# A fused attention and feed-forward kernel: one more tile between convolution and first product, bias matmuls in row groups, w2 turned by DMA

### Which function is being tuned?

```python
# heads of 8 rows; causal convolution over the last axis (512)
kv = einsum('bhil,bhjl->bijhl', k, v)                # k = v = ctx
y = causal_conv(kv, ssm_kernel) + kv * D
x = x + einsum('bijhl,bhil->bjhl', y, layernorm(x))  # q = layernorm(x)

def bit_linear(x, w, b):
    x = x / rms(x) * dim ** -0.5
    scale = 127.0 / max(abs(x), axis=-1)
    x_q = clip(round(x * scale), -128, 127) / scale
    return x_q @ (sign(w) * mean(abs(w))).T + b      # mean over the whole of w

h = gelu(bit_linear(layernorm(x), w1, b1))
out = x + bit_linear(h, w2, b2)
```

### What was edited?

- The pipeline gets one more stage: in iteration t TensorE convolves tile t, does the attention transpose of tile t-1, the first product of tile t-2, and the second product of tile t-3. The drain then holds two first products and three second products, and iteration 0 and 1 hold no first product.
- The bias rows and factors stand four times, in four groups of 32 rows. Each bias matmul reads 32 rows in place of 128, and those of the four chunks of a tile follow one another, into four different PSUM banks (two of them `ps_y` banks).
- w1 is turned on TensorE as before. All eight pairs of w2 are signed in place in their staging buffer and turned by DMA transposes straight into `w2s`. The means of w1 and w2 are computed apart.
- There are 13 staging buffers in place of 4 (nine new). ScalarE sums 13 of the pairs and VectorE 3 (before: 10 and 6).
- The order of work of every engine is rearranged for this.

```diff
+        GROUP = P // NCH
+        bias_rows = sb("bias_rows", [P, L], BF16)
...
-        w_stage = [y_out_both[:].rearrange("p a b -> p (a b)"),
-                   gq_t[:].rearrange("p a b -> p (a b)").bitcast(F32),
-                   g[:, 0:2 * L], g[:, 2 * L:4 * L]]
-        STAGES = len(w_stage)
         W_PAIRS = INNER // (2 * P)
+        TURNED = W_PAIRS
+        stages = [y_out_both[:].rearrange("p a b -> p (a b)"),
+                  gq_t[:].rearrange("p a b -> p (a b)").bitcast(F32),
+                  g[:, 0:2 * L], g[:, 2 * L:4 * L]] + [sb(f"w_stage{i}", [P, 2 * L])[:] for i in range(9)]
+        stage_of = [0, 1, 2, 3, 4, 5, 0, 1, 6, 7, 8, 4, 9, 10, 11, 12]
+        w_stage = [stages[i] for i in stage_of]
         w_sign = [gq[:, 0:2 * L], gq[:, 2 * L:4 * L], x1[1][:].bitcast(BF16), x1_b2[1][:].bitcast(BF16)]
         SIGNS = len(w_sign)
+        abs_dump = sb("abs_dump", [P, 2 * L], BF16)
+        summed_by_vector = [0, 1, 2]
+        summed_by_scalar = [3, 4, 5, 6, 7, 8, 9, 10, 11, 12, 13, 14, 15]
...
-            iteration(0, 0, True, True, False, False)
-            iteration(0, 1, True, True, True, False)
-            iteration(1, 0, True, True, True, True)
+            iteration(0, 0, True, False, False, False)
+            iteration(0, 1, True, True, False, False)
+            iteration(1, 0, True, True, True, False)
             iteration(1, 1, True, True, True, True)
...
+        def first_bank(p, n):
+            return ps_f[(p + n) % 2][:] if n < 2 else ps_y[n]
...
+            def turn_w2(pairs):
+                for k in pairs:
+                    at, block = k % 2 * 8, (k - W_PAIRS) // 2
+                    sp.wait_ge(w2_signed, k - TURNED + 1)
+                    sp.dma_start_transpose(w2s[:, at:at + 8, block * P:(block + 1) * P],
+                                           w_stage[k][:, 0:L].bitcast(BF16)).then_inc(w2_turned, 16)
...
+            for n in range(NCH):
+                whole = b1_dram[0]
+                src = bass.AP(tensor=whole.tensor, offset=whole.offset + n * L, ap=[[0, 3], [INNER, 3], [1, L]])
+                sp.dma_start(bias_rows[n * GROUP:n * GROUP + 9, :], src).then_inc(bias_in, 16)
...
+                        if not (isinstance(j, int) and t < 3):
+                            pe.wait_ge(g_ready, NCH * (t - 2))
...
-            def first_product(j, p, others, after_output, chunks=range(NCH)):
+            def multiply_tokens(xq_t, bank, n, start, stop):
+                for kb in range(LB):
+                    last = nc.tensor.matmul(bank, xq_t[:, kb, :], w1s[:, kb, n * L:(n + 1) * L],
+                                            start=(start and kb == 0), stop=(stop and kb == LB - 1))
+                if stop:
+                    last.then_inc(first_ready, 1)
+            def add_bias(xq_t, bank, n, start):
+                rows = slice(n * GROUP, (n + 1) * GROUP)
+                last = nc.tensor.matmul(bank, xq_t[rows, LB, :], bias_rows[rows, :], start=start, stop=not start)
+                if not start:
+                    last.then_inc(first_ready, 1)
+            def first_product(j, p, others, after_output):
                 t = 2 * j + p
                 pe.wait_ge(xq_t_ready, t + 1)
-                for n in chunks:
-                    bank = ps_f[(p + n) % 2]
-                    if n == 0 and others:
-                        pe.wait_ge(g_ready, NCH * t)
-                    if n == 1 and after_output:
-                        pe.wait_ge(y_ready, t - 1)
-                    if n >= 2:
-                        pe.wait_ge(g_ready, NCH * t + n - 1)
-                    for kb in range(LB):
-                        nc.tensor.matmul(bank[:], xq_t[:, kb, :], w1s[:, kb, n * L:(n + 1) * L],
-                                         start=(kb == 0), stop=False)
-                    if n == 0:
-                        pe.wait_ge(factors_t_ready, t + 1)
-                    nc.tensor.matmul(bank[:], xq_t[:, LB, :], bias_rows[:, n * L:(n + 1) * L],
-                                     start=False, stop=True).then_inc(first_ready, 1)
+                if others:
+                    pe.wait_ge(g_ready, NCH * (t - 1) + 2)
+                multiply_tokens(xq_t, first_bank(p, 0), 0, True, False)
+                pe.wait_ge(factors_t_ready, t + 1)
+                if after_output:
+                    pe.wait_ge(y_ready, t - 1)
+                pe.wait_ge(z_ready, LB * (t + 2) + 3)
+                add_bias(xq_t, first_bank(p, 0), 0, False)
+                for n in range(1, NCH):
+                    add_bias(xq_t, first_bank(p, n), n, True)
+                for n in range(1, NCH):
+                    multiply_tokens(xq_t, first_bank(p, n), n, False, True)
+            def first_product_last(j, p, xq_t):
+                t = 2 * j + p
+                pe.wait_ge(xq_t_ready, t + 1)
+                pe.wait_ge(factors_t_ready, t + 1)
+                for n in range(NCH):
+                    if p == 0:
+                        pe.wait_ge(z_ready, LB * TILES - (1 if n >= 2 else 0))
+                        if n >= 2:
+                            pe.wait_ge(g_ready, NCH * (t - 1) + n + 1)
+                    else:
+                        pe.wait_ge(g_ready, NCH * (t - 1) + n + 1)
+                    add_bias(xq_t, ps_y[n], n, True)
+                for n in range(NCH):
+                    multiply_tokens(xq_t, ps_y[n], n, False, True)
             def second_product(j, p, blocks):
                 t = 2 * j + p
                 bank = ps_f[1 - p]
                 if blocks[0] == 0:
                     pe.wait_ge(gq_t_in[0], 16 * (t + 1))
-                    pe.wait_ge(g_ready, NCH * (t + 1) + 3)
+                    pe.wait_ge(g_ready, NCH * (t + 1) + 1)
...
+            def iteration(j, p, prepare, attend, first, second):
+                now, one, two_, three, nxt = (before(j, p, n)[:2] for n in (0, 1, 2, 3, -1))
                 start = 2 * j + p if isinstance(j, int) else 99
-                if start < 2:
-                    turn_c(*nxt, False)
-                elif first:
-                    turn_attention(*one, False)
-                if convolve:
-                    convolve_head(*now, 0, range(2, 4))
-                if prepare and start >= 2:
-                    turn_c(*nxt, True)
-                if start < 2:
-                    turn_weights(range(0, 1) if start == 0 else range(10, 12))
+                if prepare and start:
+                    turn_c(*nxt)
+                convolve_head(*now, 0, range(2, 4))
+                if start == 0:
+                    turn_c(*nxt)
+                    turn_weights(range(0, 1))
+                if start == 2:
+                    total_weights(0)
+                if attend:
+                    turn_attention(*one)
+                if start == 1:
+                    turn_weights(range(6, 7))
                 convolve_head(*now, 0, range(0, 1))
-                if start == 1:
-                    turn_attention(*one, True)
-                if start < 2:
-                    turn_weights(range(1, 3) if start == 0 else range(12, 14))
+                if start == 0:
+                    turn_weights(range(1, 2))
                 convolve_head(*now, 0, range(1, 2))
                 if start < 2:
-                    turn_weights(range(3, 5) if start == 0 else range(14, 16))
+                    turn_weights(range(2, 3) if start == 0 else range(7, 8))
+                if first:
+                    turn_tokens(*two_, second)
                 convolve_head(*now, 1, range(2, 4))
-                if start == 1:
-                    total_weights()
                 if start == 0:
-                    turn_weights(range(5, 7))
-                if first and start != 1:
-                    turn_tokens(*one, second)
+                    turn_weights(range(3, 4))
+                if first:
+                    turn_factors(*two_)
                 convolve_head(*now, 1, range(0, 1))
                 if start == 0:
-                    turn_weights(range(7, 8))
+                    turn_weights(range(4, 5))
                 convolve_head(*now, 1, range(1, 2))
                 if start == 0:
-                    turn_weights(range(8, 10))
-                if start == 1:
-                    turn_tokens(*one, second)
+                    turn_weights(range(5, 6))
+                if prepare:
+                    turn_q(*nxt, attend)
+                if start == 2:
+                    pe.wait_ge(pads_set, 5)
+                    pe.wait_ge(bias_in, 16 * NCH)
                 if first:
-                    turn_factors(*one)
-                if prepare:
-                    turn_q(*nxt, first)
-                if start == 1:
-                    pe.wait_ge(pads_set, 5)
-                    pe.wait_ge(bias_in, 48)
-                    pe.wait_ge(w_mean_ready, 1)
-                if first:
-                    first_product(*one, second, second and start != 2)
-                if second and prepare:
```

(141 more changed lines are left out.)

512 lines of the change are left out of this document (254 added, 258 removed).

### What did one profiled run look like?

The page is one execution under the profiler, slowest core; times in us unless marked ns, Lnnn a source line. Parts: engine busy times, 40 slices in busy tenths (PEclk is TensorE's granted clock), DMA queues, the critical chain, the costliest instruction groups (busy, mean ns, idle before and its releaser), DMA issues.

```text
span 367.2 us, 6324 instructions
## 1 busy us (share of the span) xinstructions
PE 332.7 (91%) x1633; PEld 214.5 (58%) x1650; DVE 305.8 (83%) x731; ACT 245.9 (67%) x433; POOL 256.0 (70%) x332
## 2 busy tenths in 40 slices
PE   1695865999999999999999999999999999999594
PEld 0573754564747575757666665757474757565242
DVE  4598777498988989898989898989898998978772
ACT  2875872586776858585848585858687786838171
POOL 5610664388796979697969787888879697947310
PEclk9998788799999999999999999999999999999789
DMA  6958882018272727262625354443527272313002
GB/s 171 315 181 241 284 219 101 0 53 150 62 168 60 171 60 171 57 164 65 139 75 125 91 119 91 100 118 93 136 60 169 57 171 60 57 29 60 8 20 57
DMA packets 47587, 41.57 MB, mean 113 GB/s; under 512 B 32009, under 2 KB 32009, under 8 KB 47570
## 3 DMA queue, kind: packets, MB, share of 16 engines
q1 hardware_dynamic: 47570, 41.37, 44.5%
HBM read 29.73 MB, written 4.29 MB: 93 GB/s over the span
## 4 chain that ended last, share of the span: by engine, by line
PE 78%; DVE 7%; POOL 5%; DMA 4%; ACT 3%; issue 2%; SPq 0%; DVEq 0%; POOLq 0%
PE ps_y L497 38%; PE ps_f L546 13%; PE ps_f L562 12%; PE ps_f L550 3%; PE ps_t L508 2%; PE ps_t L468 2%; PE ps_t L479 2%; PE ps_f L700 2%; PE ps_y L640 1%; DMA gq_t<-in_L_ffn_w 1%; POOL prod L920 1%; DMA x_in<-in_x 1%; POOL folded_head L942 1%; DMA g<-in_L_ffn_w 1%; DVE z L1087 1%
## 5 line engine op out<-in xcount | busy, mean ns | idle before, releaser
L497 PE MATMUL ps_y<-prod,band 128*128 128x288 f32 x640 | 170.1, 417 | 1.0 <-DVE z L1087 1.0
L497 PEld LDWEIGHTS ps_y<-prod,band 128*128 128x128 f32 x640 | 120.1, 195 | 31.8 <-issue 2.0
L920 POOL TENSOR_TENSOR prod<-c_ext 128x1024 f32<-128x1024 f32 x31 | 73.3, 2367 | 10.3 <-ACT c_ext L722 10.3
L942 POOL TENSOR_TENSOR folded_head<-folded_head 128x352 f32<-128x352 f32 (+1 forms) x60 | 57.0, 973 | 19.0 <-DVE folded_head L1099 19.0
L546 PE MATMUL ps_f<-w1s,xq_t 128*128 128x512 bf16 x225 | 60.1, 388 | 1.0 <-issue 0.2
L562 PE MATMUL ps_f<-w2s,gq_t 128*128 128x512 bf16 x224 | 50.8, 379 | 0.0
L781 ACT ACTIVATE g<-ps_f,unit 128x512 f32<-128x512 f32 x60 | 41.0, 684 | 10.9 <-PE ps_f L550 9.6
L756 ACT ACTIVATE cent<-x,neg_mean 128x512 f32<-128x512 f32 x15 | 10.8, 722 | 55.1 <-DVE neg_mean L1124 55.1
L1087 DVE TENSOR_TENSOR z<-ps_y,q_ext 128x512 f32<-128x512 f32 x64 | 43.6, 680 | 0.0
L1179 DVE TENSOR_REDUCE gmaxs<-g 128x1 f32<-128x512 f32 x60 | 37.3, 673 | 5.1 <-ACT g L781 5.1
L1081 DVE TENSOR_TENSOR z<-ps_y,q_ext 128x384 f32<-128x384 f32 x64 | 35.2, 550 | 5.9 <-PE ps_y L497 5.7
(11 more groups left out here) (138 smaller groups left out, 482.4 us busy)
## 6 DMA issues: line engine op xcount, KB each, us to landing
band<-kern_reversed SPq DMA_DIRECT2D x32, 256.0 KB, 3.7
c_in<-in_ctx SPq DMA_DIRECT2D x16, 256.0 KB, 3.6
x_in<-in_x SPq DMA_DIRECT2D x16, 256.0 KB, 3.6
g<-in_L_ffn_w SPq DMA_DIRECT2D x8, 512.0 KB, 5.7
x_res<-in_x SPq DMA_DIRECT2D x16, 256.0 KB, 3.4
out<-y_out SPq DMA_DIRECT2D x16, 256.0 KB, 2.9
y_out<-in_L_ffn_w SPq DMA_DIRECT2D x4, 512.0 KB, 5.6
gq_t<-in_L_ffn_w SPq DMA_DIRECT2D x4, 512.0 KB, 6.2
```

The source lines that it names most:

```text
L497: last = nc.tensor.matmul(ps_y[lb][:, SKIP:NPR], band[p][:, head, at:at + P], prod[p][:, mb, head, SKIP:], start=(mb == 0), stop=(mb == lb))
L920: pe_.tensor_tensor(*products_of(p, half), ALU.mult).then_inc(prod_ready[half], 1)
L942: pe_.tensor_tensor(into, into, other, ALU.add).then_inc(sum_step, 1)
```

### What were the times without the change?

| what | value |
|---|---|
| median of 3 runs | 368.26 us |
| profiled execution: own time, span | 369.04 us, 367.2 us |
| TensorE matmul busy | 332.7 us (91%) |
| VectorE busy | 305.8 us (83%) |
| ScalarE busy | 245.9 us (67%) |
| GpSimd busy | 256.0 us (70%) |
| DMA moved | 41.57 MB |
| share of TensorE in the chain that ended last | 78% |

### Did it help?

New time over old: 0.9864, so faster.

| | time, median | profiled execution: own time, span | granted clock |
|---|---|---|---|
| before | 368.9 us (367.22 to 371.67, 4 runs) | 369.04, 367.2 us | 0.967 |
| after | 363.75 us (360.75 to 365.32, 4 runs) | 360.75, 359.0 us | 0.981 |

The ratio is 0.9864, with a 95% interval of 0.9818 to 0.9911: 1.4% faster. The profiled execution of after was its quickest; the other three had spans of 361.7 to 363.4 us at a mean granted clock of 0.965 to 0.972. So the two profiled spans are 8.2 us apart, the medians 5.2 us.

A forecast was written before the change was run, and what follows sets the result against it. The prediction took TensorE to bound the full pipeline, busy for 265.9 of 267.7 us, with VectorE at 90% behind it. Bias, w2's transposes, start idle time and drain: 368.3 - 8 - 5.5 - 12 + 2 = 344.8, say 345 us, between 334 and 359.

The forecast's parts named there:

- 8 us less for the bias: Bias matmuls of each tile: four side by side save three, 0.68 us a tile, 9.5 us over 14 tiles, counted as 8.
- 5.5 us for w2's transposes: Start, TensorE: 64 transposes turning w2, at 4.1/48 us each, leave the stretch where means and first product wait.
- 12 us of idle time at the start: First 70 us: some 12 of TensorE's 23.8 idle us go, as iterations 0 and 1 run at convolution pace.
- 2 us more for the drain: Drain: an extra first and second product, about 7 us of TensorE, partly fill its 8.8 idle us; net 2 us more.
- The prediction's own case for a slower kernel: No bias overlap, TensorE stalls, drain's chain 6 us longer, start's gain eaten: 371 us; chance of slower by over 1% 0.04.
- stalls of 1 us a tile: Tiles, in the slower case: VectorE and the longer order of waits stall TensorE by 1 us a tile, 14 us.
- VectorE as a brake: Tiles: VectorE, then at 94 to 95%, gives back some of the bias's 9.5 us, leaving 8 us.
- The 19.1 us a tile that it started from: Full pipeline before the change: TensorE busy 19.1 us for each of 14 tiles.

### Why was the prediction wrong?

The prediction was 345 us: 8 us less for the bias, 5.5 us for w2's transposes and 12 us of idle time at the start, and 2 us more for the drain. The kernel took 363.75 us, ratio 0.9864. The direction was right; the size was not. Two steps failed: that the extra products would fill the drain's idle time (8.5 us of the miss), and that 12 us of the start's idle time would go (with the transposes, 5.8 us). Full tiles add 1.0 us. The remaining 3 us or so of the miss lie between executions, as these figures are from the quickest execution of the changed kernel.

**Main cause of the outcome.** The start reaches the full pipeline 11.7 us earlier (work moved to the end set off), and each of 11 tiles takes 18.71 in place of 19.35 us, 7.0 us together; but the drain gives 10.5 us of this back. With nothing but the order of the last iteration and the drain changed, the kernel took 355.79 us, ratio 0.9652 (0.9591 to 0.9713), against 0.9864: the drain went from 62.1 to 54.3 us. So some 8 us of gain were lost to the order in which the last two tiles leave the pipeline.

**The drain: 2 us said, 10.5 us measured.** The prediction held that the extra products would partly fill the drain's 8.8 us of idle time. They did the opposite: idle time grew from 9.0 to 16.0 us. One more stage means that tile 14's first product, once right behind the last convolution, now stands in the drain together with tile 15's, and VectorE's order ties them. In the chain of waits of the changed kernel (start us, us, what) VectorE folds tile 15, sums its last head, then scales tile 14's tokens (`biggest`, 314.74), and only after all of tile 15's normalisation places tile 14's (`xq_t`, 323.38):

```profile
309.34 1.15 DVE folded_head L1190
...
311.67 1.47 DVE folded_head L1480 x2
...
313.16 1.22 DVE folded_head L1483
...
314.74 0.22 DVE biggest L1228
...
319.61 0.59 DVE cmax L1515
...
323.38 0.42 DVE xq_t L1267
```

TensorE waited 3.4 us for tile 15's attention and 3.1 us for this `xq_t`; ScalarE held back tile 14's GELUs until tile 15's factors were placed at 331.5 us, and these GELUs then held tile 15's bias for 2.6 us. The reordered drain has 4.2 us less idle time. The remaining 3.6 us of the 10.5 are busy time beyond the moved work. Part of it is the same work at a lower clock, as in this window of the changed kernel (us, busy us of the engines, granted clock):

```profile
314.88:318.00 3.12, 3.12 (x10) 1.68 (x11) 2.95 (x12) 0.81 (x1) 1.02 (x5) 0.50 0.01 3
```

The second product of tile 12 began in it, right behind the 3.4 us wait, and took 4.87 us where it takes 3.62 us at full clock. The reordered drain gave 3.6 us of busy time back too. Which of the three reordered engines gave how much no run shows. The prediction's own case for a slower kernel had the drain grow by 6 us, which was nearer; its other half, stalls of 1 us a tile, did not come.

**The start: 17.5 us said, 11.7 us measured.** The transposes did leave TensorE: its busy time there is 17.9 us less, of which about 7.5 us is moved work and 3.8 us the transposes. The prediction had 5.5 us for these, from the busy time of groups of eight, which counts the end of each group that the next work overlaps; 64 of them added to the changed kernel were 3.8 us. What failed is "some 12 of the 23.8 idle us to go": up to the conv of tile 2 the idle time did fall, by 8.2 us, from 23.8 to 15.7 us, but in iterations 2 and 3 it grew by 6.9 us, from 1.0 to 7.8 us. So idle time up to the conv of tile 4 went from 24.8 to 23.5 us only. The loads of weights did leave the chain of waits, and the next dependencies took their place: iterations 0 to 3 take 18.6, 16.1, 21.2 and 23.7 us between the starts of their convolutions, where they took 24.2, 32.3, 20.6 and 19.3 us before. The chain goes through VectorE (busy for 91% of the time from 13.45 to 49.00 us) and the attention of tiles 0 and 1, then ScalarE's sums of w2, and a total of w2 that VectorE did behind three reductions. Leaving all the sums of w2 out brought the second product of tile 0 forward by 2.1 us only; with the total moved ahead of the reductions, in the kernel with the reordered drain, it came 1.3 us earlier. What holds the rest is argued from the chain and shown by no run. Nor was TensorE short of time here: with 64 transposes added again that second product came 0.66 us later, not 5.5 us. The other 6.6 us or so of busy time that the start lost lie in the bias and in the clock: the granted clock up to the conv of tile 2 rose from 0.88 to 1.00, and of the whole start from 0.92 to 0.98. That last split is read from the windows and no run isolates it.

**The bias: 8 us said, 7.0 us measured over the 11 full tiles, of which 4.7 us is the bias.** The mechanism was right: the four matmuls begin within 0.02 us of each other. The term was over-sized per tile, 0.68 us said and 0.43 us measured, by putting back full-width bias matmuls in the same places (366.43 us, ratio 0.9931, 19.14 us a tile). The prediction priced the block of four as one matmul, 0.227 us; it takes 0.33 us, and begins 0.10 us late behind the wide ones. The other 2.3 us are of another source, which no run names; that 7.0 us came near the 8 us said is in part luck, as the bias alone would be some 6.0 us over the 14 tiles that the prediction counted (an estimate, 14 x 0.43). With only the first two narrow ones side by side and the other two each between wide matmuls, the kernel is slower than before the change (370.98 us, ratio 1.0064). The Trainium skill, "TensorEngine Tiling (Array Packing)", Key Properties, says that changing the tiling mode drains TensorE; the 0.10 us on entering the block and the dearer lone matmul agree with that. The Trainium skill, "TensorE: Matmul & The Clock Gate", Part 3, gives a measured gain of 3.07 times for four matmuls of this shape; here it is 0.87/0.33 = 2.6 times without the 0.10 us on entering the block, and 2.0 times with it, and the measurement decides.

**VectorE as a brake: not seen.** The prediction took 1.5 us off for VectorE at 94 to 95%. In the full pipeline it was busy 180.95 of 205.78 us, 88%, and TensorE 99.7%. The prediction kept VectorE's work per tile as it was; the windows show that it fell from 17.38 to 16.45 us. (The 19.1 us a tile that it started from was also low: between the convolutions of tiles 4 and 15 a tile took 19.35 us.)

### What carries over to other kernels?

One more pipeline stage moves work from the start into the drain; price the drain as a stretch of its own, with the order of each engine's queue in it, since two tiles that were apart in the full pipeline meet there and the later one's work may stand ahead of the earlier one's. Idle time at the start is gained by removing the wait that ends it only as far as the next one: here 8.2 us went and 6.9 us came back two iterations later. Here small matmuls in row groups paid when they followed one another, and cost more than full-width ones when they stood alone between wide ones.

### What did the runs show of the hardware that was not expected?

- A narrow (32-row) matmul alone between wide ones held TensorE 0.32 us, a full-width one 0.22 us; four narrow ones in four row groups held it 0.33 us together. Each time, 0.10 us more passed before the first narrow one.
- A wait of some microseconds can cost twice. Behind the 3.4 us wait that ended at 314.9 us the granted clock was 0.5 (the lower of the two levels, 1.2 GHz), and a second product that takes 3.6 us at full clock took 4.9 us. The 2.8 us wait that ended at 87 us was followed by full clock in the changed kernel, and by a second product partly at half clock, of 4.9 us, where 64 transposes had been added (granted clock 0.61 from 87.5 to 91.5 us). Four executions of the changed kernel had mean clocks of 0.965 to 0.981 and spans of 363.4 to 359.0 us, a spread nearly as large as the gain between the medians; the longest span was not the one with the lowest mean clock.
